# ScalarE's order in the windowed-attention stage: the copies of the values ahead of the relu and exponential of the linear attention

## The chip, the core and the metric

One core of one Trainium2 chip runs the whole program. The metric is the device time of one execution in microseconds (us). Engines are named as the profile does: PE (TensorE matmuls; PEld its weight loads), DVE (VectorE), ACT (ScalarE), POOL (GpSimd), SP (SyncE, here the queue that issues DMAs).

## The reference, cut to what matters

```python
x = x + conv_attention(group_norm(x))      # windows of 8x8 tokens, 12 heads of 8 channels, softmax
t = tokens(x)
t = t + linear_attention(layer_norm(t))    # below
t = t + mixture_of_experts(layer_norm(t))  # 4 experts, top 2, gelu

# conv_attention, for each window and head:
q, k, v = h @ w_qkv + b_qkv
out = softmax(q @ k.T * SCALE) @ v

# linear_attention, for each 16x16 image and head:
k, v = ...                                  # two thirds of LN(t) @ qkv_w + qkv_b
feature_map(t) = where(t >= 0, t + 1, exp(t))
A = feature_map(k).T @ feature_map(v) * gauss
out = q @ (A - lambda * A)
```

The input is 32 images of 16x16 tokens with 96 channels. The change touches two steps: the copy of the first attention's values `v` out of PSUM, and the feature map of the second attention's `k` and `v`.

## The kernel before

The kernel has two stages. In the first, the images run in 16 blocks of two images (512 tokens); each block goes through group norm, the projections, the windowed attention, the linear attention and the second layer norm. In the second, 16 tiles of 512 tokens go through the experts.

The first stage is a software pipeline written out by hand. Each engine has its own function `iteration(k, u, norm, project, attend, tail_a, tail_b)`, where `2k + u` is the number of the block whose attention is computed (line 694 on POOL, 956 on PE, 1257 on ACT, 1577 on DVE). In the same iteration four other blocks are at other steps: block `n` (two ahead) is normalised and its q and k are projected, block `j` (one ahead) gets its values and the splitting of q and k, block `a` (one behind) finishes the attention and is projected, and block `b` (two behind) goes through the linear attention. The flags say which of these exist. `project` and `tail_b` are both true in the iterations of blocks 2 to 14: 13 of the 17.

The order of the calls in `iteration` is the order of the instructions in that engine's queue. Engines meet only through semaphores (`wait_ge`, `then_inc`). PSUM places are reused by hand, and the waits protect them.

The steps that matter here:

- PE, `scores_of` (line 800): 12 matmuls for a quarter of the block's scores. `v_proj(j, half)` (787): 16 matmuls, half of the values of the next block, into the PSUM bank `FRONT`. Both halves use the same place, so half 1 waits until half 0 is copied (`v_copied`). `pv` (838): probabilities times values. `kv(b, 1)` (885): the second image's k and v of the linear attention; `kv(·, 0)` is issued at the end of the iteration before. `max_transpose` (809), `oT1` (855), `x_transpose(n)` (756), which writes to the bank `FRONT` and so waits for both halves of `v_copied`. `attn_sum(b)` (895): feature map of k times feature map of v, which waits for both images' `feat_ready`. `shifted_scores` (821): needs `pack_max`.
- ACT, `second_part` (1170), `exp_probs` (1193), `exp_kv(b, im)` (a relu into `kv_neg` at 1218 and an exponential into `kv_exp` at 1221, each with its own semaphore), `copy_v(j, half)` (two activations at 1178), `pack_max` (1185), `copy_xT` (1151), `copy_o` (1201).
- DVE, `third_part` (1393), `maxima` (1401), `max_parts` (1409, 1411), `features(b, im)` (1451): it writes `feat` from the PSUM place of kv and from `kv_exp`, one instruction per image. `normalise` (1417, 1420), `mask_attn` (1457), `gn_stats_of` (1360).

PE's order at the start of an iteration is scores 0, values half 0, pv of the last quarter, kv 1, scores 1, values half 1, max_transpose 0, oT1 0, x_transpose, attn_sum, scores 2, shifted scores 0. DVE's is third part, maxima 0, third part, features 0, max parts 0, maxima 1, features 1, normalise 0, max parts 1, mask_attn, group-norm statistics.

Of the kernel before, what the change touches and what calls it, by code (L numbers as in the profile page):

```python
# [73 lines left out]
def build(nc, x, w0, b0, wp0, bp0, w1a, b1a, wp1, bp1, lk1, lv1, lk2, lv2, gw, gb, ew1, eb1, ew2, eb2, out):  # L74
    with ExitStack() as ctx:
# [328 lines left out]
        def is_block(k, u, n):  # L404
            return isinstance(k, int) and 2 * k + u == n
# [22 lines left out]
        def after(k, u, n):  # L428

            return k + (u + n) // 2, (u + n) % 2  # L430
# [703 lines left out]
        def _(act):  # L1134
# [122 lines left out]
            def iteration(k, u, norm, project, attend, tail_a, tail_b):  # L1257
                n, j, a, b = after(k, u, 2), after(k, u, 1), after(k, u, -1), after(k, u, -2)

                drained = tail_a and not attend  # L1260
                splitting = is_block(k, u, 0)

                def when(there, step, *args):
                    if there:
                        step(*args)

                when(project, second_part, *j, 0)
                when(project, second_part, *j, 1)
                when(tail_a, exp_probs, *a, 3)
                when(tail_b, exp_kv, *b, 0)  # L1270
                when(project, copy_v, *j, 0)
                when(tail_b, exp_kv, *b, 1)
                when(project, copy_v, *j, 1)
                when(splitting, weight_rounding, 0)
                when(attend, pack_max, k, u, 0)
                when(norm, copy_xT, *n)
                when(tail_a, copy_o, *a, 1)
                when(drained, exp_gate)
                when(drained, input_part, 0, 0)
                when(drained, input_part, 1, 1)  # L1280
                when(attend, exp_probs, k, u, 0)
                when(tail_b, copy_aproj, *b)
                when(attend, pack_max, k, u, 1)
                when(attend, exp_probs, k, u, 1)
                when(splitting, weight_rounding, 1)
                when(tail_a, copy_oT, *a)
                when(attend, pack_max, k, u, 2)
                when(norm, gn_apply, *n)
                when(attend, copy_o, k, u, 0)
                when(attend, exp_probs, k, u, 2)  # L1290
                when(norm, first_part, *n, 0)
                when(splitting, weight_rounding, 2)
                when(attend, pack_max, k, u, 3)
                when(tail_b, copy_h2T, *b)
                when(norm, first_part, *n, 1)
                when(tail_a, copy_h1T, *a)
                when(splitting, weight_rounding, 3)
# [21 lines left out]
            act.activation(wq1T[:, :], ps[0:C, TAIL_A, 0:C + 1], ACT.Copy, scale=SCALE).then_inc(wq1T_copied, 1)  # L1319
            act.activation(wproj1T[:, :], wproj1T_ps, ACT.Copy).then_inc(wq1T_copied, 1)  # L1320
            schedule(act, iteration)


# [468 lines left out]
```

## Time and profile before

| what | value |
|---|---|
| time, median of 3 | 658.28 us (657.62 to 660.65) |
| time of the profiled execution | 660.0 us |
| its span, first to last instruction | 658.2 us |
| mean granted clock of TensorE | 0.964 of full speed |
| busy: DVE | 515.6 us, 78% |
| busy: POOL | 112.7 us, 17% |
| first stage | up to about 375 us |

The profiled execution's own time is 1.8 us above its span; that is what lies around the first and last instruction. It is 1.7 us above the median of the three runs. A busy share is an average over both stages. In the rows of instructions, the first number is the start in us, the second the time during which the group was busy, and a bracket at the end says how long the engine was idle before it and what ended that.

### The profile page before, as it was taken

The page shows a single profiled execution, that of the slowest core. Times are in us where ns is not written, and L with a number is a line of the kernel's source. Part 1 is how long each engine was busy: PE and PEld are TensorE (multiplying, and loading weights), DVE is VectorE, ACT ScalarE, POOL GpSimd, SP SyncE. Part 2 cuts the span into 40 slices and gives each one's busy share as a digit, 9 for nine tenths or more (in the row PEclk, how much of TensorE's full clock was granted, in tenths as well). Part 3 has the DMA queues.
Part 4 walks back from the last instruction along what each step waited for, and adds up shares of the span by engine and source line. Part 5 has one row for each costly group of instructions (what it writes and reads, how often), then busy time and mean ns, then how long its engine had stood idle before and what let it go on. Part 6 is the DMA issues. An engine that isn't in the chain of part 4 may idle for free.

```text
span 658.2 us, 19911 instructions
## 1 busy us (share of the span) xinstructions
PE 599.0 (91%) x6860; PEld 422.8 (64%) x6860; DVE 515.6 (78%) x1349; ACT 506.4 (77%) x876; POOL 112.7 (17%) x284
## 2 busy tenths in 40 slices
PE   5778898999999999999899789999999999999995
PEld 2345676776777776777766456566666666666663
DVE  5746788888888888888856857888888888888885
ACT  2476677888877888877755358798989898989983
POOL 5501133112333122333113323000000000000000
PEclk8777899999999999999979989899999999999998
DMA  8675354565454565454500242144434434344421
GB/s 162 170 182 144 94 157 119 144 163 155 105 150 120 142 164 145 112 146 116 132 10 14 61 101 67 32 105 96 98 95 97 105 92 94 97 105 94 100 72 24
DMA packets 65534, 72.09 MB, mean 110 GB/s; under 512 B 36250, under 2 KB 56284, under 8 KB 63964
## 3 DMA queue, kind: packets, MB, share of 16 engines
q1 hardware_dynamic: 62922, 69.76, 42.5%
q10 hardware_dynamic: 2578, 1.88, 1.4%
q8 instruction: 20, 0.33, 0.2%
q14 instruction: 14, 0.11, 0.1%
HBM read 40.02 MB, written 22.15 MB: 94 GB/s over the span
## 4 chain that ended last, share of the span: by engine, by line
PE 58%; DVE 21%; ACT 7%; issue 7%; POOL 2%; DMA 2%; POOLq 1%; SPq 1%; DVEq 1%; ACTq 0%
PE ps L946 7%; PE ps L947 6%; PE ps L923 6%; PE ps L925 5%; PE ps L924 5%; PE ps L885 4%; PE ps L800 3%; PE ps L938 3%; PE ps L776 2%; DVE neg_max L1401 2%; PE ps L911 2%; DVE ln_stats L1430 2%; DVE hidden_part L1711 2%; PE ps L895 2%; DVE h L1488 2%
## 5 line engine op out<-in xcount | busy, mean ns | idle before, releaser
L1711 DVE TENSOR_TENSOR hidden_part<-hidden,hidden_part 128x512 fp32r<-128x512 f32 x192 | 128.5, 688 | 45.0 <-ACT hidden_part L1332 36.4
L1331 ACT ACTIVATE hidden<-ps,up_bias 128x512 f32<-128x512 f32 x192 | 132.2, 689 | 31.9 <-PE ps L947 31.7
L1332 ACT ACTIVATE hidden_part<-ps,up_bias 128x512 fp32r<-128x512 f32 x192 | 131.0, 682 | 0.0
L946 PE MATMUL ps<-in_a,up_a 128*128 128x512 f32 x192 | 83.7, 436 | 0.0
L923 PE MATMUL ps<-hidden_part,down_part 128*96 128x512 f32 x192 | 77.2, 402 | 1.6 <-DVE hidden_part L1711 1.4
L947 PE MATMUL ps<-in_b,up_b 128*128 128x512 f32 x192 | 76.6, 399 | 0.0
L925 PE MATMUL ps<-hidden_part,down_part 128*96 128x512 f32 x192 | 76.3, 398 | 0.0
L924 PE MATMUL ps<-hidden_part,down_part 128*96 128x512 f32 x192 | 76.0, 396 | 0.0
L1401 DVE TENSOR_REDUCE neg_max<-ps 128x12 f32<-128x768 f32 x64 | 61.0, 953 | 13.2 <-PE ps L800 11.4
L1193 ACT ACTIVATE probs<-ps 128x768 f32<-128x768 f32 x64 | 51.4, 803 | 24.0 <-PE ps L821 24.0
L1185 ACT ACTIVATE q_packed<-ps 24x768 bf16<-24x768 bf16 x64 | 51.3, 802 | 12.2 <-PE ps L809 10.1
L946 PEld LDWEIGHTS ps<-in_a,up_a 128*128 128x128 f32 x192 | 36.7, 191 | 20.8 <-issue 11.9
L838 PEld LDWEIGHTS ps<-probs,v_heads 128*32 128x32 f32 x1536 | 31.8, 112 | 20.5 <-issue 12.7
L838 PE MATMUL ps<-probs,v_heads 128*32 128x64 f32 x1536 | 39.3, 225 | 4.8 <-ACT probs L1193 2.8
L635 POOL TENSOR_TENSOR gn_rstd<-gn_var,minus_half 96x2 f32<-96x2 f32 x16 | 12.2, 763 | 177.4 <-DVE gn_var L1381 177.4
L923 PEld LDWEIGHTS ps<-hidden_part,down_part 128*96 128x96 f32 x192 | 31.2, 163 | 15.4 <-issue 4.1
L947 PEld LDWEIGHTS ps<-in_b,up_b 128*128 128x128 f32 x192 | 36.7, 191 | 5.6
L925 PEld LDWEIGHTS ps<-hidden_part,down_part 128*96 128x96 f32 x192 | 31.3, 163 | 13.7 <-issue 0.2
L924 PEld LDWEIGHTS ps<-hidden_part,down_part 128*96 128x96 f32 x192 | 31.3, 163 | 12.3
L821 PE MATMUL ps<-q_packed,k_split 120*64 120x64 bf16 x1536 | 37.2, 200 | 1.9 <-ACT q_packed L1185 1.8
L953 PE MATMUL ps<-ident_b 128*128 128x512 bf16 x96 | 31.7, 459 | 7.3 <-DVE ident_b L1636 5.4
L800 PE MATMUL ps<-k_split,q_packed 96*64 96x128 bf16 x768 | 34.9, 229 | 3.7 <-DVE neg_max L1401 3.5
(194 smaller groups left out, 1165.5 us busy)
## 6 DMA issues: line engine op xcount, KB each, us to landing
mix_rows<-mix_dram SPq DMA_DIRECT2D x16, 768.0 KB, 5.3
parts_dram<-parts_room SPq DMA_DIRECT2D x32, 288.0 KB, 2.7
q_packed<-parts_dram SPq DMA_DIRECT2D x16, 576.0 KB, 4.6
k_split<-parts_dram SPq DMA_DIRECT2D x32, 288.0 KB, 5.5
parts_dram<-parts_room SPq DMA_DIRECT2D x32, 192.0 KB, 2.4
in_c<-in_a SPq DMA_DIRECT2D x64, 64.0 KB, 4.3
x_in<-in_x SPq DMA_DIRECT2D x64, 48.0 KB, 4.0
parts_dram<-parts_room SPq DMA_DIRECT2D x32, 96.0 KB, 2.3
```

Of the source, the lines that this page charges most:

```text
L800: last = pe.matmul(s_ps[w2 * T:(w2 + 1) * T, hp // 3, 2 * (hp % 3):2 * (hp % 3) + 2, :], q_packed[u][0:KROWS, hp, w * T:(w + 1) * T], k_sp ...
L838: last = pe.matmul(o_ps[g * VW:(g + 1) * VW, r * NIT + at:r * NIT + at + T], v_heads[u][:, w, hp, :], probs[p % 2][:, hp, w2 * T:(w2 + 1) ...
L923: pe.matmul(out, w_parts[0], x_parts[0], start=start, stop=False)
L924: pe.matmul(out, w_parts[1], x_parts[0], start=False, stop=False)
L925: return pe.matmul(out, w_parts[0], x_parts[1], start=False, stop=stop)
L946: pe.matmul(up_bank(u, n), up_a[:, e, cols], in_a[u][:, :], start=False, stop=False)
L947: pe.matmul(up_bank(u, n), up_b[:, e, cols], in_b[u][:, :], start=False, stop=True).then_inc(up_ready, 1)
L1193: act.activation(probs[p % 2][:, :, :].rearrange("p (b h) t -> p b (h t)", b=2), pT_ps, ACT.Exp, scale=SCALE).then_inc(probs_ready, 1)
L1331: act.activation(hidden[n % 4][:, :], up_bank(u, n), ACT.Gelu, bias=bias).then_inc(hidden_ready, 1)
L1332: act.activation(hidden_parts[n % 4][0][:, :], up_bank(u, n), ACT.Gelu, bias=bias)\
L1401: dve.tensor_reduce(neg_max[:, :].rearrange("p (b h) -> p b h", b=2), s_ps, AX.X, ALU.max, negate=True)\
L1711: dve.tensor_tensor(hidden_parts[n % 4][1][:, :], hidden[n % 4][:, :], hidden_parts[n % 4][0][:, :].bitcast(F32), ALU.subtract).then_inc(h ...
```

## The change

In ACT's `iteration`, the two calls of `copy_v` each change places with the call of `exp_kv` ahead of them. Nothing is added or removed, no semaphore and no wait is altered, and no other engine's order is touched.

```diff
                 when(tail_a, exp_probs, *a, 3)
+                when(project, copy_v, *j, 0)
                 when(tail_b, exp_kv, *b, 0)
-                when(project, copy_v, *j, 0)
+                when(project, copy_v, *j, 1)
                 when(tail_b, exp_kv, *b, 1)
-                when(project, copy_v, *j, 1)
                 when(splitting, weight_rounding, 0)
                 when(attend, pack_max, k, u, 0)
```

The order before is relu and exponential of image 0, values half 0, relu and exponential of image 1, values half 1. The order after is values half 0, relu and exponential of image 0, values half 1, relu and exponential of image 1. Where `tail_b` is false (blocks 0 and 1) or `project` is false (block 15 and the iteration that drains), the order of the instructions is the same in both.

## Rows read from the trace of the kernel before

**Rows 1.** The page's first part: engine, busy us (share of the span), instructions.

```profile
PE 599.0 (91%) x6860; PEld 422.8 (64%) x6860; DVE 515.6 (78%) x1349; ACT 506.4 (77%) x876; POOL 112.7 (17%) x284
```

**Rows 2.** The chain of work, 116 to 124 us: start, us, what.

```profile
119.01 0.24 issue
...
119.65 0.33 ACT v_heads L1178
...
120.03 0.64 PE ps L756 x4
120.67 0.69 PE ps L895 x8
```

**Rows 3.** Timeline of ACT, 116 to 120 us, the iteration of an even block.

```profile
116.56 0.48 ACT L1218 ACTIVATE kv_neg<-ps 128x384 f32<-128x384 f32 x1
117.12 0.52 ACT L1221 ACTIVATE kv_exp<-kv_neg 128x384 f32<-128x384 f32 x1
...
118.32 0.49 ACT L1218 ACTIVATE kv_neg<-ps 128x384 f32<-128x384 f32 x1
118.90 0.52 ACT L1221 ACTIVATE kv_exp<-kv_neg 128x384 f32<-128x384 f32 x1
119.33 0.64 ACT L1178 ACTIVATE v_heads<-ps 64x192 f32<-64x192 f32 x2
120.00 0.80 ACT L1185 ACTIVATE q_packed<-ps 24x768 bf16<-24x768 bf16 x1
```

**Rows 4.** Timeline of PE in the same iteration.

```profile
116.19 0.62 PE L787 MATMUL ps<-wqkv,xh 97*64 97x48 f32 x16
...
118.57 0.62 PE L787 MATMUL ps<-wqkv,xh 97*64 97x48 f32 x16
...
120.50 0.84 PE L895 MATMUL ps<-feat 128*96 128x96 f32 x8
```

**Rows 5.** Timeline of DVE in the same iteration.

```profile
118.80 0.96 DVE L1401 TENSOR_REDUCE neg_max<-ps 128x12 f32<-128x768 f32 x1
119.68 0.55 DVE L1451 SCALAR_TENSOR_TENSOR feat<-ps,kv_exp 128x384 f32<-128x384 f32 x1
```

**Rows 6.** An exponential and the features that wait for it, in the draining iterations (timeline).

```profile
356.98 0.52 ACT L1221 ACTIVATE kv_exp<-kv_neg 128x384 f32<-128x384 f32 x1
...
357.54 0.56 DVE L1451 SCALAR_TENSOR_TENSOR feat<-ps,kv_exp 128x384 f32<-128x384 f32 x1 [0.87 <-ACT kv_exp L1221]
```

**Rows 7.** Timeline of PE in the iteration of an odd block, 136 to 141 us.

```profile
138.29 0.62 PE L787 MATMUL ps<-wqkv,xh 97*64 97x48 f32 x16
...
140.29 0.84 PE L895 MATMUL ps<-feat 128*96 128x96 f32 x8
```

**Rows 8.** Timeline of ACT in the iteration of that odd block.

```profile
139.05 0.65 ACT L1178 ACTIVATE v_heads<-ps 64x192 f32<-64x192 f32 x2
```

**Rows 9.** Timeline, iteration of block 14, the last with both calls.

```profile
316.86 0.62 PE L787 MATMUL ps<-wqkv,xh 97*64 97x48 f32 x16
...
317.61 0.65 ACT L1178 ACTIVATE v_heads<-ps 64x192 f32<-64x192 f32 x2
...
318.62 0.92 PE L895 MATMUL ps<-feat 128*96 128x96 f32 x8 [0.51 <-DVE feat L1451]
```

**Rows 10.** Waits of ACT, 76 to 334 us: who waited for whom, us, times, longest.

```profile
ACT probs L1193 <- PE ps L821: 19.6, 27, 1.1
```

**Rows 11.** Waits of PE in the same stretch.

```profile
PE ps L756 <- ACT v_heads L1178: 3.0, 12, 0.3
```

**Rows 12.** Stretches: us, then busy of PE, PEld, DVE, ACT, POOL, granted clock, DMA.

```profile
130.00:132.00 2.00, 1.34 (x28) 0.65 (x27) 1.86 (x12) 1.62 (x3) 1.65 (x4) 1.00 0.19 49
...
329.00:331.00 2.00, 0.91 (x6) 0.65 (x7) 1.41 (x6) 1.27 (x2) 1.69 (x7) 0.84 0.28 70
331.00:333.00 2.00, 2.00 (x29) 1.57 (x28) 0.00 (x0) 0.94 (x2) 0.37 (x2) 0.50 0.00 0
```

**Rows 13.** Timeline of PE, 54 to 58 us, in the iteration of block 0.

```profile
55.22 1.10 PE L787 MATMUL ps<-wqkv,xh 97*64 97x48 f32 x16
```

## The prediction

> **What bounds the kernel now.** I read the busy shares first. TensorE is busy for 91% of the span and ScalarE for 77% [rows 1], which suggests that an order on ScalarE is free. A share doesn't decide that, so I then read the chain of work inside one iteration of the first stage. It goes from ScalarE to TensorE and back to VectorE: ScalarE's `copy_v` half 1, then TensorE's `x_transpose`, then its `attn_sum` [rows 2]. So in this stretch ScalarE's queue is on the path that sets the end, and TensorE stands idle 12 times for those copies, 3.0 us in all [rows 11]. Third I read the timelines of the three engines over the same few us, to see who is early and who is late [rows 3 to 5]. All the iterations in question repeat in pairs, an even block and an odd one with slightly different times, so I work out one of each and the last one, block 14, which has no `x_transpose`.
>
> **What the change moves.** It adds no instruction, no DMA and no semaphore. SyncE's queue waits for nothing that ScalarE does in these calls, and GpSimd neither. What changes is which wait of ScalarE stands ahead of what. `copy_v` waits for `v_proj`, and what is now queued behind that wait is the relu and exponential, for which `features` on VectorE and then `attn_sum` on TensorE wait.
>
> *The first swap, values half 0 ahead of `exp_kv` 0.* ScalarE is free for it at 116.56 [rows 3]. TensorE ends half 0 of the values at 116.19 + 0.62 = 116.81 [rows 4]. What a copy needs beyond that end I take from the copy of half 1: it starts at 119.33 and the matmuls end at 118.57 + 0.62 = 119.19, so 0.14 us [rows 3, 4]. Half 0 is thus copied from 116.95, not after the relu and exponential; ScalarE idles for 0.39 us. A copy occupies ScalarE for 0.67 us (119.33 to 120.00), a relu up to its exponential for 0.58 us (118.32 to 118.90), an exponential up to the next instruction for 0.43 us (118.90 to 119.33) [rows 3]. So relu 0 starts at 117.62, exponential 0 at 118.20, and it ends at 118.72, 1.08 us later than before (117.12 + 0.52 = 117.64). What hides this: `features` 0 and `max_parts` 0 come later on VectorE, and `maxima` 1 behind them. `maxima` 1 moves from 118.80 by no more than those 1.08 us and then ends by 118.80 + 1.08 + 0.96 = 120.84 [rows 5], where `features` 1, as the next paragraph shows, can't start before 121.1 anyway. `max_transpose` 0 and `oT1` 0 on TensorE move by up to as much, into the time in which it would otherwise wait for `attn_sum`. This swap alone would be worth little. Its benefit, that half 1 of the values may be computed earlier, is nothing: `v_proj` half 1 starts at 118.57 without any idle time ahead of it, behind scores 1 in TensorE's own queue [rows 4].
>
> *The second swap, values half 1 ahead of `exp_kv` 1.* After exponential 0 ScalarE is free at 118.20 + 0.43 = 118.63. Half 1 of the values only ends at 119.19 and is copied, as before, at 119.33. Before, the relu and exponential of image 1 filled ScalarE until just that moment; the chain shows the copy held by 0.24 us of issue until 119.25, which is 0.06 us behind TensorE's end [rows 2, 4]. So in both orders this copy starts at 119.33: `x_transpose` gains nothing. But the relu and exponential of image 1 now come behind it. Relu 1 starts at 119.33 + 0.67 = 120.00, exponential 1 at 120.58, and it ends at 121.10 (before 119.42). `features` 1 starts 0.04 us later [rows 6], at 121.14, and ends at 121.69 (before it started at 119.68 [rows 5]). `attn_sum` follows after 0.06 us (in block 14: `features` was the releaser and I take the same handover), at 121.75. Before it started at 120.50 [rows 4], right behind `x_transpose`. That is 1.25 us later. Standing idle ahead of it costs `attn_sum` 0.08 us more: 0.92 us where it waited [rows 9] against 0.84 us where it did not [rows 4]. An even block therefore loses **1.33 us**.
>
> *The odd block.* Values half 1 ends at 138.29 + 0.62 = 138.91 and its copy starts at 139.05, again 0.14 us later [rows 7, 8]. From there the same steps: 139.05 + 0.67 + 0.58 + 0.52 + 0.04 + 0.55 + 0.06 = 141.47 against 140.29 [rows 7], so 1.18 us, and with the 0.08 us **1.26 us**.
>
> *Block 14.* 317.61 + 2.42 = 320.03 against 318.62 [rows 9]: **1.41 us**. It already has its idle time ahead of `attn_sum`, so nothing is added.
>
> **Why nothing takes it up.** Behind `attn_sum` in TensorE's queue stand scores 2 and shifted scores 0, for which `exp_probs` 0 on ScalarE waits; on VectorE `mask_attn` waits for `attn_sum`, and the group-norm statistics and `maxima` 2 are queued behind it. `pack_max` 0 on ScalarE is itself late by 121.01 - 120.00 = 1.01 us, less than `attn_sum`. So from about 123 us on all three queues are late by the same amount, and whatever comes later, with all its waits, is moved as a whole. A wait can only absorb a delay if what ends it is not late too. The waits later in the iteration, as ScalarE's 27 for the shifted scores, 19.6 us in all [rows 10], are for work that is late by as much.
>
> **The sum.** Blocks 2 to 13 are six even and six odd: 6 x 1.33 + 6 x 1.26 = 15.5 us. With block 14, 15.5 + 1.4 = **16.9 us**. The profiled execution would go from 660.0 to 676.9 us and its span from 658.2 to 675.1. It is 1.7 us above the median of the three runs; against that median the forecast is 658.3 + 16.9 = **675.2 us**, 2.6% slower.
>
> **Bounds of the uncertain terms.** The one term that the trace does not show directly is when the values of half 1 are there. Upwards it is closed: the copy started at 119.33 in the old order, and TensorE is no later up to then. Downwards: half 1 starts on TensorE at 118.57, and if its results were there after half of its 0.62 us, each block would lose 0.31 us less, 13 x 0.31 = 4.0 us in all, so 671.2 us. Each of the two handovers (0.04 and 0.06 us) may be 0.1 us longer, 13 x 0.2 = 2.6 us, so 677.8 us. I take the rows as they stand, since even block, odd block and block 14 give the same 0.13 to 0.14 us between matmuls and copy.
>
> The end of those matmuls in the profile is a modelled one. The Trainium skill's page Perfetto Trace Analysis, section Tensor Engine Instruction, says so of every matmul: the end is computed from the size of the instruction, and the semaphore moves only after PSUM has all the bytes. By that the true end could lie on either side of the row's.
>
> **The rivals.**
>
> *A. Part of it is taken up.* If the delay met, in each iteration, a wait for something that is not late (a DMA, an earlier result of GpSimd), about half could go: 666.7 us, say 663 to 670. For it: ScalarE has idle time in every iteration. Against it: what ends those waits is TensorE's work behind `attn_sum` [rows 10]. Chance 0.08.
>
> *B. No change.* The delay is hidden as a whole, 658.3 us. This is what follows if ScalarE, at 77% busy, is off the path everywhere. It would need `attn_sum` to be reached by TensorE only at 121.75 anyway, and TensorE was there at 120.50. Chance 0.05. The same page of the Trainium skill, section Identifying the Most-Contended Engine, has the rule behind this view: the engine with the highest occupancy is the one that counts; by it an order on ScalarE would be worth nothing. The chain of this trace speaks against that here.
>
> *C. Faster.* Values half 1 is ready as soon as ScalarE gets to it, and the copy then ends before the old one, so that TensorE's wait at `x_transpose` goes: 3.0 us in all [rows 11], 655.3 us. It decides itself at one point: the results of half 1 must be there by 118.63, and TensorE starts them at 118.57. And `attn_sum`, right behind, must not wait for `features` 1. Chance 0.04.
>
> *D. TensorE's clock falls too.* After `x_transpose`, which ends at 120.67 or slightly later, TensorE stands idle until 121.75, once per block. The granted clock has such falls: behind a stretch with 0.91 of 2.00 us busy it went to 0.50 (1.2 of 2.4 GHz) and stayed there for three stretches of 2 us, while one with 1.34 of 2.00 us busy, in every block, left it at 1.00 [rows 12]. At the low level the 16 matmuls of the values take 1.10 us against 0.62 [rows 13, 4], so some 6 us of such work lose 6 - 6 x 0.62 / 1.10 = 2.6 us. If every one of the 13 blocks had such a fall, 34 us would come on top: 709 us. Against it: the new gap of about 1 us stands between stretches where TensorE is fully busy. Chance 0.03. The Trainium skill's page TensorE: Matmul & The Clock Gate, section Part 1, has the rule that low activity throttles the clock by half; that the trace agrees is shown by the fall just named, and whether one more gap is enough is open.
>
> **How the numbers follow.** The forecast, 675.2 us, has 0.80. The range of 8 in 10 takes in the bounds (671.2 and 677.8) and on the low side the upper part of rival A, so 669 to 678.5 us; B, C, D and the rest of A stay out. About 0.5% (3.3 us) is what a measurement of this kernel can tell from no change. Faster by more than that: part of C and of what I can't name, 0.04. Within it: B and the rest, 0.05. Slower: forecast, A and D, 0.91.
>
> **What would show it.** In the changed kernel the period of two blocks, from `attn_sum` to that of the next but one, should grow by 2.6 us. `copy_v` half 1 should have idle time of about 0.7 us ahead of it, ended by TensorE L787, and half 0 some 0.4 us. `attn_sum` (L895) should wait for `features` (L1451) in 13 iterations, 0.8 to 1.1 us each (more in block 14). `x_transpose` should wait for `copy_v` no longer than before. The second stage (after some 375 us, then 392) should be as long as before. I am wrong if the copy of half 1 starts well before the old place relative to TensorE's matmuls, if a wait for a DMA shows up at the start of the iterations, or if the granted clock in the blocks leaves 1.00.

## The result: 4.3% slower, and the profile after

The changed kernel takes 687.7 us (median of 4, 683.5 to 690.3) against 658.0 us of the kernel before: ratio 1.043, 95% interval 1.037 to 1.048 (the quotient of the two medians alone is 1.045). That is 29.7 us more where 16.9 were forecast, and above the range. The profiled execution took 690.1 us, its span is 688.3 us.

The page of the changed kernel, its first part and two lines of the second (busy tenths and granted clock in 40 slices of 17.2 us), and below them the clock's row of the kernel before (slices of 16.5 us):

```profile
PE 618.0 (90%) x6860; PEld 438.6 (64%) x6860; DVE 518.1 (75%) x1349; ACT 510.8 (74%) x876; POOL 112.9 (16%) x284
...
PE   5787898889888898888988978999999999999995
...
PEclk9669659999999999999698999999999999999999
...
PEclk8777899999999999999979989899999999999998
```

TensorE is busy for 19 us more than in [rows 1] with the same 6860 matmuls. No matmul was added, so they ran longer: the second sign, after the time itself, that something else than waiting has grown. The clock's row dips to 6 and 5 in slices 5 and 6, which lie between 69 and 103 us, and again at slice 20. The kernel before has no such dip between its slices 6 and 20.

**Where the waits are now.** TensorE's timeline in a block with full clock (start, busy, instruction, idle before and what ended it):

```profile
235.20 0.62 PE L787 MATMUL ps<-wqkv,xh 97*64 97x48 f32 x16
235.75 0.65 PE L838 MATMUL ps<-probs,v_heads 128*32 128x64 f32 x24
...
237.53 0.62 PE L787 MATMUL ps<-wqkv,xh 97*64 97x48 f32 x16
239.17 0.23 PE L809 MATMUL ps<-ident_b,neg_max_parts 128*24 128x128 bf16 x1 [1.02 <-DVE neg_max_parts L1411]
...
240.70 0.92 PE L895 MATMUL ps<-feat 128*96 128x96 f32 x8 [0.38 <-DVE feat L1451]
```

ScalarE's, in the same block:

```profile
234.88 0.79 ACT L1193 ACTIVATE probs<-ps 128x768 f32<-128x768 f32 x1
236.45 0.66 ACT L1178 ACTIVATE v_heads<-ps 64x192 f32<-64x192 f32 x2 [0.78 <-PE ps L838]
237.14 0.49 ACT L1218 ACTIVATE kv_neg<-ps 128x384 f32<-128x384 f32 x1
237.72 0.52 ACT L1221 ACTIVATE kv_exp<-kv_neg 128x384 f32<-128x384 f32 x1
238.20 0.66 ACT L1178 ACTIVATE v_heads<-ps 64x192 f32<-64x192 f32 x2
238.89 0.49 ACT L1218 ACTIVATE kv_neg<-ps 128x384 f32<-128x384 f32 x1
239.47 0.53 ACT L1221 ACTIVATE kv_exp<-kv_neg 128x384 f32<-128x384 f32 x1
240.02 0.80 ACT L1185 ACTIVATE q_packed<-ps 24x768 bf16<-24x768 bf16 x1
```

The idle time ahead of the first copy is ended by L838, which is `pv`, not by the value matmuls L787. `copy_v` has two waits. The first is for its matmuls. The second (line 1175, `pv_done`) keeps the values of two blocks ago from being overwritten while `pv` still reads them, since block `j` and block `a` share a buffer. The matmuls of `pv` end at 235.75 + 0.65 = 236.40, the copy starts at 236.45. The prediction had looked at the first wait only. The second copy starts without idle time, just when its matmuls (237.53 + 0.62 = 238.15) are through.

The chain of work of the changed kernel in that stretch:

```profile
236.79 0.33 ACT v_heads L1178
...
237.14 0.50 ACT kv_neg L1218
...
237.72 0.53 ACT kv_exp L1221
...
238.28 0.03 DVE feat L1451
...
238.75 0.17 DVE neg_max_parts L1409
...
239.22 0.06 DVE neg_max L1401
...
240.10 0.56 DVE feat L1451
...
240.70 0.93 PE ps L895 x8
```

It no longer goes through the second copy and `x_transpose`, as in [rows 2], but through the first: copy half 0, exponential 0, `features` 0, `max_parts` 0, `maxima` 1, `features` 1, `attn_sum`. The path that the prediction had costed ends at nearly the same time: exponential 1 ends at 239.47 + 0.53 = 240.00, and `features` 1 starts at 240.10.

**Where the time went.** The start of `attn_sum` (L895) marks each block. In the changed kernel, blocks 2, 3, 7, 9, 13 and 14:

```profile
85.50 1.59 PE L895 MATMUL ps<-feat 128*96 128x96 f32 x8 [0.59 <-DVE feat L1451]
112.56 0.92 PE L895 MATMUL ps<-feat 128*96 128x96 f32 x8 [0.38 <-DVE feat L1451]
...
198.46 0.92 PE L895 MATMUL ps<-feat 128*96 128x96 f32 x8 [0.38 <-DVE feat L1451]
...
240.70 0.92 PE L895 MATMUL ps<-feat 128*96 128x96 f32 x8 [0.38 <-DVE feat L1451]
...
326.20 1.07 PE L895 MATMUL ps<-feat 128*96 128x96 f32 x8 [0.38 <-DVE feat L1451]
352.31 0.92 PE L895 MATMUL ps<-feat 128*96 128x96 f32 x8 [0.82 <-DVE feat L1451]
```

In the kernel before, two blocks at full clock:

```profile
199.85 0.84 PE L895 MATMUL ps<-feat 128*96 128x96 f32 x8
...
239.52 0.84 PE L895 MATMUL ps<-feat 128*96 128x96 f32 x8
```

From 198.46 to 240.70 are two undisturbed blocks, that is two in which the clock stays at 1.00: 42.24 us. Before, two such blocks take 39.67 us. That is 2.57 us per pair; the prediction said 2.6. But from 85.50 to 112.56, one block, are 27.06 us instead of about 21.0, and from 326.20 to 352.31 are 26.11 us. The stretches of the changed kernel around these places and around one of two smaller ones (us, then busy of PE, PEld, DVE, ACT, POOL, granted clock, DMA):

```profile
85.00:100.00 15.00, 14.50 (x176) 13.11 (x178) 9.81 (x43) 7.12 (x12) 2.35 (x6) 0.50 0.19 43
100.00:102.00 2.00, 2.00 (x22) 0.79 (x18) 1.10 (x5) 1.28 (x2) 1.79 (x6) 0.61 0.38 80
176.00:178.00 2.00, 1.64 (x15) 1.45 (x16) 1.34 (x6) 1.59 (x3) 0.00 (x0) 0.66 1.05 307
178.00:180.00 2.00, 2.00 (x42) 1.94 (x37) 1.90 (x6) 0.68 (x1) 0.00 (x0) 0.50 0.96 237
...
324.00:326.00 2.00, 1.15 (x9) 0.83 (x9) 1.86 (x5) 1.85 (x5) 0.00 (x0) 1.00 0.42 58
326.00:328.00 2.00, 1.80 (x26) 1.63 (x28) 1.66 (x8) 1.40 (x3) 0.00 (x0) 0.71 0.98 295
328.00:340.00 12.00, 12.00 (x152) 10.78 (x150) 7.62 (x34) 5.24 (x8) 2.27 (x5) 0.50 0.15 39
```

The columns' seventh entry, 0.50, is the granted clock. It was at half (1.2 of 2.4 GHz) for over 12 us from 326 on, behind a stretch in which TensorE was busy for 1.15 of 2.00 us; that stretch holds most of the new gaps. Before, the clock was at 1.00 in every one of the blocks 3 to 13.

Four intervals from one `attn_sum` to the next hold a fall. An interval like them without one takes 21.04 us, and the last, from block 13's to block 14's, takes 21.20 us in the run after_filled below. So the falls cost 27.06 - 21.04 = 6.0, 22.08 - 21.04 = 1.0, 22.09 - 21.04 = 1.1 and 26.11 - 21.20 = 4.9 us: 13.0 us together. The order costs 6 pairs by 2.57 us, and in block 14 21.20 - 19.66 = 1.5 us: 17.0 us. Together that makes 30.0 us of the 30.1 us by which the spans differ.

Two further differences cancel, and both go with the clock. `attn_sum` of block 2 is 4.9 us later (85.50 against 80.58 us), of which the order explains 1.3; the clock was at 0.50 from 76 us on, where before it was at 1.00. And from block 15's `attn_sum` on the rest is 3.7 us shorter than before (314.2 against 317.9 us): in the second stage the clock of the kernel before fell three times between 378 and 424 us, and that of the changed kernel stayed at 1.00. That the two are of one size is a coincidence of these two executions.

Three of the four falls begin in the iterations of blocks 6, 10 and 13. The first is older: the clock had already gone to 0.56 between 74 and 76 us, ahead of the first instruction that the change moves, as it also falls there before; but before, it was back at 1.00 from 76 us on, and here it stayed low until about 101 us. That the new gaps kept it low is not shown: in first_only and second_only, below, it was back by 78 us.

### The profile page after: what moved, and what is told of

The parts are those of the page before. It is cut to its first block, busy times and chain, and to the rows that moved or that the text cites. A ratio compares the mean times of both kernels' runs of the same rounds, so it can differ in the third digit from the quotient of the medians.

```text
span 688.3 us, 19911 instructions
## 1 busy us (share of the span) xinstructions
PE 618.0 (90%) x6860; PEld 438.6 (64%) x6860; DVE 518.1 (75%) x1349; ACT 510.8 (74%) x876; POOL 112.9 (16%) x284
## 4 chain that ended last, share of the span: by engine, by line
PE 59%; DVE 20%; ACT 8%; issue 8%; POOL 2%; DMA 1%; POOLq 1%; DVEq 1%; SPq 1%; ACTq 0%
PE ps L946 7%; PE ps L923 5%; PE ps L947 5%; PE ps L925 5%; PE ps L924 5%; PE ps L800 3%; PE ps L885 3%; PE ps L938 3%; PE ps L895 2%; PE ps L821 2%; PE ps L776 2%; PE ps L838 2%; PE ps L911 2%; PE ps L953 2%; DVE hidden_part L1711 2%
## 5 line engine op out<-in xcount | busy, mean ns | idle before, releaser
L838 PEld LDWEIGHTS ps<-probs,v_heads 128*32 128x32 f32 x1536 | 33.8, 117 | 20.6 <-issue 13.0
L838 PE MATMUL ps<-probs,v_heads 128*32 128x64 f32 x1536 | 41.6, 233 | 4.4 <-ACT probs L1193 2.8
L800 PE MATMUL ps<-k_split,q_packed 96*64 96x128 bf16 x768 | 37.8, 241 | 2.7 <-DVE neg_max L1401 2.6
L821 PE MATMUL ps<-q_packed,k_split 120*64 120x64 bf16 x1536 | 39.6, 206 | 0.5 <-ACT q_packed L1185 0.4
```

What stands on the lines that cost most here:

```text
L800: last = pe.matmul(s_ps[w2 * T:(w2 + 1) * T, hp // 3, 2 * (hp % 3):2 * (hp % 3) + 2, :], q_packed[u][0:KROWS, hp, w * T:(w + 1) * T], k_sp ...
L821: last = pe.matmul(pT_ps[odd * T:(odd + 1) * T, hp // 3, at:at + T], k_split[u][:, odd, hp, w, :], q_packed[u][:, hp, w * T:(w + 1) * T], ...
L838: last = pe.matmul(o_ps[g * VW:(g + 1) * VW, r * NIT + at:r * NIT + at + T], v_heads[u][:, w, hp, :], probs[p % 2][:, hp, w2 * T:(w2 + 1) ...
```

## The experiments

**1 and 2: one swap at a time.**

```diff
 first_only
+                when(project, copy_v, *j, 0)
                 when(tail_b, exp_kv, *b, 0)
-                when(project, copy_v, *j, 0)
                 when(tail_b, exp_kv, *b, 1)
                 when(project, copy_v, *j, 1)
```

> Only the first swap: copy_v half 0 ahead of exp_kv 0; the second pair keeps its old order. Theory 1 (the copy waits for pv of the last quarter, and the exponential of image 0 is on a path of its own: features 0, max_parts 0, maxima 1, features 1, attn_sum): the period of two blocks grows from 39.7 to about 42.2 us, as with both swaps, so 16 to 17 us from the order alone, plus whatever TensorE's clock loses, 670 to 690 us in all. copy_v half 0 has 0.8 us of idle time ahead of it, ended by PE L838. Theory 2 (the prediction's steps: half 0 is held only by its own matmuls, and the first swap is worth little): copy_v half 0 starts 0.5 us earlier than that, two blocks take at most 41.1 us, at most 9 us more in all.

```diff
 second_only
                 when(tail_b, exp_kv, *b, 0)
                 when(project, copy_v, *j, 0)
+                when(project, copy_v, *j, 1)
                 when(tail_b, exp_kv, *b, 1)
-                when(project, copy_v, *j, 1)
```

> Only the second swap: copy_v half 1 ahead of exp_kv 1; the first pair keeps its old order. Both theories: relu and exponential of image 1 come behind a copy that can't start before its matmuls, two blocks take 42.0 to 42.3 us, 15 to 17 us from the order alone. Theory 1 adds that first_only shows the same, so that the two swaps don't add up; theory 2 has nearly all of the loss here and little in first_only.

Measured: first_only 688.7 us, ratio 1.043 (1.038 to 1.048); second_only 680.7 us, ratio 1.031 (1.026 to 1.037). In first_only two undisturbed blocks, an odd and an even one, take 21.20 + 21.03 = 42.23 us. Its first copy waits for `pv`, and TensorE has the gap of 1.02 us ahead of `max_transpose` 0 (timeline of first_only):

```profile
260.24 0.66 ACT L1178 ACTIVATE v_heads<-ps 64x192 f32<-64x192 f32 x2 [0.83 <-PE ps L838]
...
262.93 0.65 ACT L1178 ACTIVATE v_heads<-ps 64x192 f32<-64x192 f32 x2
262.96 0.23 PE L809 MATMUL ps<-ident_b,neg_max_parts 128*24 128x128 bf16 x1 [1.02 <-DVE neg_max_parts L1411]
```

In second_only two blocks take 20.96 + 21.13 = 42.09 us, and TensorE has one gap instead of two (timeline of second_only):

```profile
207.80 0.62 PE L787 MATMUL ps<-wqkv,xh 97*64 97x48 f32 x16
...
208.47 0.66 ACT L1178 ACTIVATE v_heads<-ps 64x192 f32<-64x192 f32 x2 [1.04 <-PE ps L787]
...
209.74 0.52 ACT L1221 ACTIVATE kv_exp<-kv_neg 128x384 f32<-128x384 f32 x1
...
210.29 0.56 DVE L1451 SCALAR_TENSOR_TENSOR feat<-ps,kv_exp 128x384 f32<-128x384 f32 x1 [1.31 <-ACT kv_exp L1221]
...
210.91 0.92 PE L895 MATMUL ps<-feat 128*96 128x96 f32 x8 [1.08 <-DVE feat L1451]
```

So the two swaps don't add up. Per pair of blocks the first alone costs 42.23 - 39.67 = 2.56 us, the second alone 2.42 us, both 2.57 us. Each opens a path of its own to `features` 1, and the two happen to be equally long. The prediction's sentence that the first swap alone would be worth little does not hold. The step that it costed, the second swap, costs 2.42 us per pair alone, where the prediction had 1.33 + 1.26 = 2.59 for it.

**3 to 5: the wait for `pv` taken away.** `copy_v` writes to a buffer of its own that nobody reads, and needs no wait for `pv_done`. The kernel thereby leaves the new values out of what `pv` computes.

```diff
+        v_aside = sb1("v_aside", [128, NW, HP, VW])
...
-                if not is_first(k):
-                    act.wait_ge(pv_done, NP * (nth(k, u) - 2))
...
-                    last = act.activation(v_heads[u][odd * T:(odd + 1) * T, ws, :, odd * 16:odd * 16 + HD],
+                    last = act.activation(v_aside[odd * T:(odd + 1) * T, ws, :, odd * 16:odd * 16 + HD],
```

On the order of first_only:

> As first_only, but copy_v writes to a buffer of its own that no one reads, so it needs no wait for pv (the values never reach pv: that part is left out of what is computed). It takes the wait for pv_done away and nothing else. Theory 1: copy_v half 0 starts some 0.5 us earlier, right behind its own matmuls (PE L787 as releaser), and a block takes some 0.5 us less than in first_only, so two blocks about 41.1 us. Theory 2: no difference to first_only.

On the order with both swaps:

> Both swaps, with copy_v writing to a buffer of its own and no wait for pv (the values never reach pv: that part is left out of what is computed). Theory 1 (two paths, each of which alone carries nearly the whole loss): the path through features 0 is relieved by 0.5 us, the one through copy_v half 1, relu 1 and exponential 1 isn't, so two blocks still take 42.0 to 42.3 us, where first_aside took 41.0. Theory 2 (there is one path, through the wait for pv): two blocks take about 41.1 us here too.

On the old order:

> The control of the two runs with the buffer aside: the old order, copy_v to a buffer of its own, no wait for pv (that part is left out of what is computed). If the buffer and the missing wait have no effect of their own, two blocks take 39.7 us as in the kernel before and the time is 656 to 662 us.

Measured, one execution each: first_aside 665.5 us, two blocks 20.45 + 20.55 = 41.00 us; after_aside 679.3 us, two blocks 20.97 + 21.13 = 42.10 us; before_aside 654.3 us, two blocks 19.78 + 19.89 = 39.67 us. The time of the last lies 1.7 us below the range expected of it; its blocks are those of the kernel before. ScalarE and TensorE in first_aside (timeline; its lines are shifted by one: L788 is the matmuls of the values, L810 `max_transpose`):

```profile
239.25 0.79 ACT L1192 ACTIVATE probs<-ps 128x768 f32<-128x768 f32 x1
240.24 0.66 ACT L1177 ACTIVATE v_aside<-ps 64x192 f32<-64x192 f32 x2 [0.20 <-PE ps L788]
...
242.96 0.23 PE L810 MATMUL ps<-ident_b,neg_max_parts 128*24 128x128 bf16 x1 [0.38 <-DVE neg_max_parts L1410]
```

The idle time ahead of the copy falls from 0.8 to 0.20 us and its releaser changes from `pv` to the value matmuls, and each block gains 0.6 us. With both swaps in place the same relief of the first path gives nothing, since the second path is still there. This shows both halves of theory 1: the first path runs through the wait for `pv`, and there are two paths of nearly equal length. Without the wait a block still loses (41.00 - 39.67) / 2 = 0.67 us to the first swap: even by its own assumption the prediction's "worth little" was wrong.

These runs also bear on the clock. In the profiled execution of first_only seven falls begin in the iterations of blocks 2 to 13, and in that of first_aside none. The two differ in the wait (and the buffer written), which leaves TensorE gaps of 1.02 and 0.21 us in the one and of 0.38 and 0.22 us in the other. first_aside is 23 us faster, of which the shorter blocks explain 6 x 1.23 = 7.4 us. It is one execution.

**6 and 7: TensorE's gaps filled.** Both swaps stay. In the blocks concerned `keep_busy` adds matmuls of the identity, 512 columns each, into a PSUM bank that is free there.

```diff
 after_filled
+                if attend and project and tail_b:
+                    keep_busy(P_BANKS + 1, 4)
                 when(attend, max_transpose, k, u, 0)
...
+                if attend and project and tail_b:
+                    keep_busy(P_BANKS + 1, 1)
                 when(tail_b, attn_sum, *b)
```

> Both swaps, and in the 13 blocks concerned five matmuls of 512 columns into a free PSUM bank fill TensorE's two new gaps: four ahead of max_transpose 0, one ahead of attn_sum (0.22 us each at full clock). Theory C (what lies above 16.9 us is TensorE's clock, which falls because of the new gaps): the order's loss stays, 42.2 us per two blocks, the granted clock is 1.00 in all blocks from 2 to 13, and the time is 672 to 677 us, with less spread between runs. Theory Q (it is not the clock: something else in the queues costs 10 to 15 us): the time stays at 684 to 690 us or rises.

after_small_gap_filled has the second insertion alone:

> As after_filled, but without the four matmuls ahead of max_transpose 0: TensorE's gap of 1.02 us per block stays, only that ahead of attn_sum (0.36 us) gets its one matmul. If the clock falls because of the large gap: falls to 0.50 in some of the blocks 2 to 13 as in the changed kernel, 681 to 690 us. If it fell because of the small one, ahead of attn_sum: no falls, 672 to 677 us. The order's own loss stays at 42.2 us per two blocks in both.

Measured: after_filled 676.7 us (median of 6, 670.5 to 680.1), ratio 1.025 (1.020 to 1.031). In its profile all blocks from 3 to 13 take 21.0 to 21.5 us from one `attn_sum` to the next, two undisturbed ones 21.04 + 21.18 = 42.22 us: the order's loss is untouched, and the falls inside the blocks are gone. Against the runs of before beside it (660.0) it is 16.7 us slower, which is the order's loss (17.0) within the measurement. after_small_gap_filled: 678.6 us (673.6 to 681.9), ratio 1.029 (1.022 to 1.035). TensorE in that kernel (timeline, lines shifted by two):

```profile
227.93 0.23 PE L809 MATMUL ps<-ident_b,neg_max_parts 128*24 128x128 bf16 x1 [1.02 <-DVE neg_max_parts L1413]
...
228.91 0.38 PE L953 MATMUL ps<-ident_b 128*128 128x512 bf16 x1
...
229.45 0.75 PE L895 MATMUL ps<-feat 128*96 128x96 f32 x6 [0.17 <-DVE feat L1453]
```

The large gap is still there and yet the profiled execution shows no fall in blocks 3 to 13; only block 14 has one (24.92 us to the next `attn_sum` where before it was 21.63). So in this execution the large gap alone did not bring the clock down there. The time lies between the two ranges named ahead, below the 681 to 690 us for the large gap and above the 672 to 677 us for the small one, so it gives the fault to neither alone; first_only and first_aside, which have the same small gap, say that the large one matters. second_only, with one gap of 1.08 us, fits in: in its profiled execution two falls begin in blocks 2 to 13, against seven in first_only with 1.02 and 0.21 us, and it is 8 us faster at nearly the same loss of order. One matmul of 512 columns in each block, at no cost in the block's time, brought the median from 687.7 to 678.6 us. Five brought it to 676.7 us; the two intervals overlap, so whether the other four matter is open.

**8: a fall that the old order has, too.** In the iteration of block 14 of the kernel before, eight fills where the next block's projections are missing.

```diff
 before_last_filled
                 spare(0, 4, 0)
+                if project and not norm:
+                    pe.wait_ge(v_copied, NB * IM)
+                    keep_busy(FRONT, 4)
                 when(attend, pv, k, u, 2)
...
                 spare(2, 4, 4)
+                if project and not norm:
+                    keep_busy(FRONT, 4)
```

> The old order, and in the iteration of block 14, where the projections of a next block are missing, eight matmuls of 512 columns fill TensorE's idle time ahead of pv 2 and of h1_transpose. Theory C (idle time of TensorE costs its clock): the fall to 0.50 between 331 and 337 us goes, and with it some 2 to 3 us; 655 to 658 us against 658 to 660. Theory Q: the fills only delay what stands behind them, 0 to 1.8 us slower.

Measured: 657.5 us (median of 12) against 658.5 (median of 17), ratio 0.998 (0.995 to 1.000). In its profile (stretches, as above) the clock is up:

```profile
328.00:330.00 2.00, 1.36 (x31) 1.05 (x31) 1.70 (x9) 0.83 (x2) 1.71 (x6) 1.00 0.33 74
330.00:332.00 2.00, 1.82 (x33) 1.04 (x30) 0.62 (x3) 1.24 (x3) 1.09 (x5) 1.00 0.17 33
332.00:334.00 2.00, 2.00 (x19) 1.20 (x19) 0.58 (x1) 1.62 (x3) 0.00 (x0) 1.00 0.00 0
```

In [rows 12] the clock was 0.50 there. From block 14's `attn_sum` to the next it takes 19.06 us instead of 21.63. The median moves by only 1.0 us, and the interval just takes in no change: a gain of that size is not resolved. before_aside, with no fills, took 19.06 us there as well, so the kernel before doesn't have this fall in every execution, and a fill can only save what is lost on the average. That the fills kept the clock up here is therefore not shown.

## Why the prediction was wrong: the clock's loss was left out of the sum

- **The step that failed is the clock, which the sum put at nothing and rival D at 0.03.** D had a price of 34 us, for a fall in each of 13 blocks, and lay outside the range. There was no case for falls in some of them. Four took 13.0 us of the profiled execution (6.0 of them the one that had begun ahead of the change), about as much as the result lies above the forecast (29.7 - 16.9 = 12.8), and with the gaps filled the kernel is 16.7 us slower, against 16.9 forecast. How many falls an execution has varies, so part of the agreement of 13.0 with 12.8 is luck. D's 2.6 us for one fall lies between the 1.0 and the 6.0 us measured; what it had wrong is how many there would be and how likely any was. "The new gap of about 1 us stands between stretches where TensorE is fully busy" did not hold as an argument: the old block already had its idle time elsewhere (1.34 of 2.00 us busy [rows 12]), and the new stretch of 1.15 of 2.00 us comes on top of it. The Trainium skill's page TensorE: Matmul & The Clock Gate, section Part 1, says that the clock gate follows how busy TensorE has been; the filled kernels agree, at 676.7 and 678.6 us against 687.7.
- **The order's loss was right in size**: 2.57 us per pair of blocks measured, 2.6 predicted, and 1.5 in block 14, 1.4 predicted.
- **The path was half right.** The second swap does what was said; alone it costs 2.42 us per pair. The first swap was called worth little, and alone it costs 2.56 us. Two things were missed. One is `copy_v`'s second wait, for `pv`. The other is that `features` 1, which stood at 119.68, would have been about a microsecond late even at the prediction's own latest end for `maxima` 1 (120.84). That time was compared with a `features` 1 that the second swap had already delayed, so the first looked free. That the sum came out is luck in this part: a second path that the prediction did not see happens to be no longer than the one it costed.
- **The handover of 0.14 us was misread.** The copy of half 1 starts 0.05 us behind its matmuls where it waits for them (208.47 against 207.80 + 0.62 in second_only). In the kernel before it stood at 0.14 us because ScalarE itself had only then finished the exponential; the "issue" of 0.24 us in [rows 2] was not a wait for TensorE. It was 0.09 us off and changed the sum little.
- **That nothing takes the delay up** was right: the undisturbed blocks show the full loss. Rivals A, B and C did not happen.
- **The signs named ahead**: the pair of blocks grew by 2.57 us, as said. Idle time of about 0.7 us ahead of the second copy was not there (the first had 0.78 us instead), and TensorE's wait came in two pieces, 1.02 us at `max_transpose` 0 and 0.38 us at `attn_sum`, not as one at `attn_sum`. The second stage was not as long as before but 3.7 us shorter, by the clock. That the granted clock in the blocks leaves 1.00 was named as what would make the forecast wrong, and it did.

## What to carry to other kernels

Before an instruction is moved ahead in a queue, list every wait that it brings, the one that protects its destination too, and then follow each instruction that it passes to its last reader; cost each swap alone, against the old times. Where a change opens a gap on TensorE once per iteration, a price for the clock belongs in the sum and in the range, with falls in some iterations as a case of its own, not only in all or none. If such a gap can't be avoided, filling it with matmuls into a free bank cost nothing in the iteration's time here and gave back about 11 of 30 us.

## What the runs showed of the hardware

A gap of about 1.0 us and one of 0.38 us in a 21 us iteration were enough to bring the granted clock to 0.50 inside three of the profiled execution's blocks, for some 3 us in two of them and 14 us in the third, while the same two gaps in the other blocks did nothing. How busy TensorE was in the stretch just before does not tell the two apart: behind one with 1.15 of 2.00 us busy (324 to 326 us) the clock fell, and behind one with 0.71 of 2.00 us busy (350 to 352 us) it stayed at 1.00. With one matmul of 512 columns in the smaller gap the clock was at 1.00 in all blocks 3 to 13 of one profiled execution, and with the larger gap cut to 0.38 us (first_aside) in blocks 2 to 13 of another. Which of the otherwise equal iterations falls, and why the clock comes back after 3 us in one and after 14 or 27 us in another, is open. I take the falls as what spreads the changed kernel's time over 6.8 us. The mean granted clocks of its four runs fit: 0.936 at 690.1 and 690.3 us, 0.941 at 685.3 us, 0.954 at 683.5 us.
